# Feeding the residual through TensorE: a second load of x, transposed into the convolution's banks, in place of a DRAM copy

### What does this kernel compute?

```python
x = x + deform_conv(ln_c(x), weight, bias, offset_w, offset_b)   # 3x3, bilinear samples at learned offsets
t = to_tokens(x)                                                 # (4, 4096, 256)
t = t + moe(ln_t(t), router_w, w1, b1, w2, b2)                   # moe(n) = n + top-2 of 8 experts
x = from_tokens(t)
```

### What does the change do?

`resid` is gone, and with it GpSimd's addition, the store in phase A and the load in phase B. In phase B the sync engine loads x once more, channels on partitions, into a tile `xc` (it replaces the tile `xres`). Before the first tap of each of the two PSUM banks TensorE transposes four blocks of 128 x 128 of x into the bank, which starts it (`start=True` on the first block), and all matmuls of the convolution then accumulate (`start=False`). VectorE adds the convolution's bias, broadcast over the tokens, in place of the residual, when it empties a bank. The bias is now loaded at the start of phase B, into a tile that it shares with `b2_sb`.

```diff
@@ sync engine @@
-            sp.dma_start(cbias, bass.AP(conv_b.tensor, 0, [[0, P], [1, C]])).then_inc(s_bias, 16)
...
-                if on(i, 0):
-                    sp.wait_ge(a_res, i + 1)
-                    sp.dma_start(resid[ds(i, 1), :, :].rearrange("a p n -> (a p) n"),
-                                 xres_out[q].rearrange("p j c -> p (j c)")).then_inc(s_res[q], 16)
...
-            def load_resid(i):
-                sp.dma_start(xres[:, :, :].rearrange("p j c -> p (j c)"),
-                             resid[ds(i, 1), :, :].rearrange("a p n -> (a p) n")).then_inc(s_xr, 16)
+            def load_again(i):
+                b, g = i // GPI, i % GPI
+                src = x.rearrange("b (k p) n -> b p k n", p=P)[ds(b, 1), :, :, ds(g * TOK, TOK)]
+                sp.dma_start(xc[:, :, :], src.rearrange("a p k n -> (a p) k n")).then_inc(s_xc, 16)
...
+            sp.wait_ge(s_b2, 1)
+            sp.dma_start(cbias, bass.AP(conv_b.tensor, 0, [[0, P], [1, C]])).then_inc(s_cb, 16)
             sp.wait_ge(s_set, 16 * G)
-            for q in range(2):
-                sp.wait_ge(s_res[q], 16 * (G // 2))
-            load_resid(0)
+            load_again(0)
...
                     load_set(i, 1)
-                    sp.wait_ge(s_ev, 2 * i)
-                    load_resid(i)
...
                     load_set(i + 1, 0)
+                    sp.wait_ge(s_xT, 2 * (i + 1))
+                    load_again(i + 1)
@@ GpSimd, phase A @@
-            def phase_a(i, q, first):
-                pool.wait_ge(a_xt, i + 1)
-                if not first:
-                    pool.wait_ge(s_res[q], 8 * (i - q))
-                pool.tensor_tensor(xres_out[q], xtok[q],
-                                   cbias.rearrange("p (a c) -> p a c", a=1).broadcast_to([P, TILES, C]),
-                                   ALU.add).then_inc(a_res, 1)
@@ ScalarE, phase A @@
-                    if not isinstance(i, int) or i >= 2:
-                        act.wait_ge(a_res, i - 1)
@@ VectorE, evacuate @@
                 if h == 0:
-                    dve.wait_ge(s_xr, 16 * (i + 1))
                     after(dve, s_init, 2 * i)
                 dve.tensor_tensor(x1[:, 2 * h:2 * h + 2, :], bank(2 + h).rearrange("p (j c) -> p j c", c=C),
-                                  xres[:, 2 * h:2 * h + 2, :], ALU.add).then_inc(s_ev, 1)
+                                  cbias.rearrange("p (a c) -> p a c", a=1).broadcast_to([P, 2, C]),
+                                  ALU.add).then_inc(s_ev, 1)
@@ TensorE, conv_pair @@
-                    if t == 0 and j % 2 == 0 and not first:
-                        pe.wait_ge(s_ev, 2 * i + j // 2 - 1)
+                    if t == 0 and j % 2 == 0:
+                        if not first:
+                            pe.wait_ge(s_ev, 2 * i + j // 2 - 1)
+                        pe.wait_ge(s_xc, 16 * (i + 1))
+                        turn(2 + j // 2, [xc[:, k, jj * P:(jj + 1) * P] for jj in (j, j + 1) for k in range(CC)]).then_inc(s_xT, 1)
...
-                                            start=t == 0 and n == 0, stop=t == KK - 1 and n == 5)
+                                            start=False, stop=t == KK - 1 and n == 5, skip_group_check=True)
```

More of the change, by code:

```diff
@@ L52, in build @@
     table_flat = table.rearrange("b y x h (c o) -> (b y x h c) o", o=1)
-    resid = nc.dram_tensor("resid", (G, P, TILES * C), f32, kind="Internal").ap()
     sets = nc.dram_tensor("sets", (G, 2, P, WI), f32, kind="Internal").ap()
@@ L80, in tok4 @@
             return work[:, s:s + 1, :].rearrange("p s (j c) -> p (s j) c", j=TILES)
-        xtok, xnorm, xres_out = [tok4(2), tok4(3)], [tok4(4), tok4(5)], [tok4(6), tok4(7)]
+        xtok, xnorm = [tok4(2), tok4(3)], [tok4(4), tok4(5)]
         offs_sb = work[0:OM, 8, 0:ROWS * PX].rearrange("p (r x) -> p r x", r=ROWS)
@@ L94, in build @@
         stage_e = moe[:, 1:5, :].rearrange("p s n -> p (s n)")
-        xres = sb("xres", [P, TILES, C])
+        xc = sb("xc", [P, CC, TOK])
         tnT_hi = sb("tnT_hi", [P, CC, TOK], f32r)
@@ L104, in build @@
         b1_sb = sb("b1_sb", [P, NE, 2])
-        b2_sb = sb("b2_sb", [3 * NE, C])
+        cbias_sb = sb("cbias_sb", [P, C])
+        cbias, b2_sb = cbias_sb[:, :], cbias_sb[0:3 * NE, :]
         small = sb("small", [P, 380])
@@ L123, in build @@
         comb24 = cst[:, 0:TILES * 3 * NE].rearrange("p (j e) -> p j e", j=TILES)
-        spare = xres[:, :, :].rearrange("p j c -> p (j c)")
+        spare = xc[:, :, :].rearrange("p k n -> p (k n)")
         _, pos, flr, gt, clp, w_hi1, w_lo0 = [spare[:, 72 * n:72 * (n + 1)] for n in range(7)]
@@ L130, in build @@
         samp_flat = samp[:, :, :, :].rearrange("p a q c -> p (a q c)")
-        cbias, zero_sb = samp_flat[:, 0:C], samp_flat[:, C:C + ENTRY]
+        zero_sb = samp_flat[:, C:C + ENTRY]
         sel = cst[0:OM, C_SEL:C_PART].rearrange("p (x o) -> p x o", x=3)
@@ L140, in build @@
         a_t1 = sem("a_t1"); a_xt = sem("a_xt"); a_ve = sem("a_ve"); a_std = sem("a_std"); a_nb = sem("a_nb"); a_xn = sem("a_xn")
-        a_res = sem("a_res"); a_t2 = sem("a_t2"); a_hi = sem("a_hi"); a_lo = sem("a_lo")
+        a_t2 = sem("a_t2"); a_hi = sem("a_hi"); a_lo = sem("a_lo")
         a_oc = sem("a_oc"); a_os = sem("a_os"); a_ot = sem("a_ot"); a_off = sem("a_off"); a_pos = sem("a_pos"); a_set = sem("a_set")
-        s_tab = [sem("s_tab0"), sem("s_tab1")]; s_res = [sem("s_res0"), sem("s_res1")]; s_set = sem("s_set")
+        s_tab = [sem("s_tab0"), sem("s_tab1")]; s_set = sem("s_set")
         s_stage = sem("s_stage"); s_ehi = sem("s_ehi"); s_elo = sem("s_elo")
@@ L148, in build @@
         s_neg = sem("s_neg"); s_slp = sem("s_slp"); s_stat = sem("s_stat"); s_ident = sem("s_ident")
-        s_conv = sem("s_conv"); s_ev = sem("s_ev"); s_xr = sem("s_xr")
+        s_conv = sem("s_conv"); s_ev = sem("s_ev"); s_xc = sem("s_xc"); s_xT = sem("s_xT"); s_cb = sem("s_cb")
         s_ve = sem("s_ve"); s_std = sem("s_std"); s_nb = sem("s_nb"); s_tn = sem("s_tn"); s_tnT = sem("s_tnT")
@@ L342, in _ @@
                     pool.memset(edge.bitcast(f32), 0.0).then_inc(s_zero, 1)
-            pool.wait_ge(s_bias, 16 * 6)
-            def phase_a(i, q, first):
-                pool.wait_ge(a_xt, i + 1)
-                if not first:
-                    pool.wait_ge(s_res[q], 8 * (i - q))
-                pool.tensor_tensor(xres_out[q], xtok[q],
-                                   cbias.rearrange("p (a c) -> p a c", a=1).broadcast_to([P, TILES, C]),
-                                   ALU.add).then_inc(a_res, 1)
[L353 to L357, removed]
             pool.wait_ge(s_tabz, 16 * 4 * B)
@@ L362, in _ @@
                 pool.wait_ge(s_tab[q], 16 * 4 * (G // 2))
-                pool.wait_ge(s_res[q], 16 * (G // 2))
             pool.wait_ge(a_t2, G)
@@ L438, in _ @@
                 if i == O_LAG:
-                    act.wait_ge(s_bias, 16 * 6)
+                    act.wait_ge(s_bias, 16 * 5)
                 phase_a(i, i % 2)
@@ L451, in _ @@
             experts_high(0)
-            act.activation(b2_hi, b2_sb[:, :], ACT.Copy).then_inc(s_b2hi, 1)
+            act.activation(b2_hi, b2_sb, ACT.Copy).then_inc(s_b2hi, 1)
             def first_corner(i, m, first):
@@ L681, in _ @@
                     dve.wait_ge(s_b2hi, 1)
-                    dve.tensor_scalar(b2_sb[:, :], b2_sb[:, :], cst[0:3 * NE, C_PART:C_PART + 1], None,
+                    dve.tensor_scalar(b2_sb, b2_sb, cst[0:3 * NE, C_PART:C_PART + 1], None,
                                       ALU.mult).then_inc(s_b2raw, 1)
@@ L685, in _ @@
                     dve.scalar_tensor_tensor(b2_parts, b2_hi.bitcast(f32), cst[0:3 * NE, C_PART + 1:C_PART + 2],
-                                             b2_sb[:, :], ALU.mult, ALU.add).then_inc(s_b2, 1)
+                                             b2_sb, ALU.mult, ALU.add).then_inc(s_b2, 1)
                 phase_a(i, i % 2)
@@ L858, in phase_b @@
                             add_expert(n, a - A_L2 - 1)
+                    if first and m == LAST_PAIR[1] + 2:
+                        dve.wait_ge(s_cb, 16)
                     if samp_ and m == LAST_PAIR[1] + 2:
```

### What does the profiler show before the change?

How to read it: one execution, slowest core, us unless ns; L and a number is a source line. 1 busy time by engine, 2 the same in 40 slices (tenths; PEclk the granted TensorE clock), 3 DMA queues, 4 the chain that set the end, 5 groups by cost and what they waited for, 6 DMA issues and landing times.

```text
span 3134.2 us, 73433 instructions
## 1 busy us (share of the span) xinstructions
PE 3004.0 (96%) x22688; PEld 2777.5 (89%) x22688; DVE 2832.6 (90%) x7881; ACT 2055.5 (66%) x3818; POOL 1456.9 (46%) x1198
## 2 busy tenths in 40 slices
PE   5886799999999999999999999999999999999998
PEld 5776699999999999999999999999999999999997
DVE  6898999999999999999999999999999999999984
ACT  5554566666766666666667666766666666676664
POOL 3232744545455554454554455444545445544430
PEclk9998999999999999999999999999999999999999
DMA  9997867777777767766767777677767777767750
GB/s 283 283 266 231 316 230 233 231 231 233 230 233 235 230 224 231 236 226 233 232 228 237 232 231 231 226 231 230 232 231 231 232 231 232 234 225 231 233 166 14
DMA packets 248292, 719.81 MB, mean 230 GB/s; under 512 B 41627, under 2 KB 75315, under 8 KB 247867
## 3 DMA queue, kind: packets, MB, share of 16 engines
q0 software_dynamic: 165888, 604.05, 58.8%
q1 hardware_dynamic: 82363, 115.24, 12.0%
HBM read 647.54 MB, written 71.65 MB: 229 GB/s over the span
## 4 chain that ended last, share of the span: by engine, by line
PE 78%; DVE 9%; issue 5%; ACT 4%; SPq 1%; DMA 1%; DVEq 1%; POOL 0%; ACTq 0%
PE ps L971 23%; PE ps L986 21%; PE ps L1002 19%; PE ps L946 9%; DVE samp L699 3%; ACT moe L496 2%; PE ps L1043 2%; PE ps L959 1%; DVE moe L737 1%; PE ps L1055 1%; DVE xres L599 1%; DMA sets<-xres 1%; DVE small L721 1%; ACT h_hi L508 1%; SPq L266 1%
## 5 line engine op out<-in xcount | busy, mean ns | idle before, releaser
L375 POOL DMA_INDIRECT work<-table,set_b x576 | 699.6, 1215 | 680.1 <-DVE samp L699 569.3
L375 POOL DMA_INDIRECT work<-table,set_a x576 | 678.0, 1177 | 705.8 <-DVE samp L699 591.0
L542 ACT ACTIVATE sT_hi<-ps 128x512 fp32r<-128x512 f32 x576 | 343.8, 597 | 808.0 <-PE ps L946 807.9
L971 PE MATMUL ps<-cw,sT_hi 128*128 128x256 f32 x4608 | 864.3, 284 | 0.2 <-ACT sT_lo L469 0.2
L971 PEld LDWEIGHTS ps<-cw,sT_hi 128*128 128x128 f32 x4608 | 745.0, 189 | 44.2 <-DVE sT_lo L705 2.2
L986 PE MATMUL ps<-tnT_hi,big 128*128 128x512 f32 x2048 | 766.8, 415 | 1.8 <-ACT moe L511 1.8
L1002 PE MATMUL ps<-big,h_hi 128*128 128x256 f32 x4096 | 744.7, 280 | 6.1 <-DVE moe L737 6.0
L699 DVE SCALAR_TENSOR_TENSOR samp<-work,set_a,samp 128x256 f32<-128x256 f32 x1728 | 721.4, 477 | 5.0 <-ACT samp L463 1.9
L699 DVE SCALAR_TENSOR_TENSOR samp<-work,set_b,samp 128x256 f32<-128x256 f32 x1728 | 717.9, 478 | 4.2 <-ACT samp L463 1.4
L971 PE MATMUL ps<-cw,sT_lo 128*128 128x256 f32 x2304 | 652.3, 283 | 0.0
L1002 PEld LDWEIGHTS ps<-big,h_hi 128*128 128x128 f32 x4096 | 638.0, 188 | 15.6 <-issue 5.4
(11 more groups left out here) (113 smaller groups left out, 3360.4 us busy)
## 6 DMA issues: line engine op xcount, KB each, us to landing
table<-work SPq DMA_DIRECT2D x128, 256.0 KB, 5.1
work<-in_x SPq DMA_DIRECT2D x32, 512.0 KB, 5.6
resid<-work SPq DMA_DIRECT2D x32, 512.0 KB, 5.7
xres<-resid SPq DMA_DIRECT2D x32, 512.0 KB, 4.4
out<-moe SPq DMA_DIRECT2D x64, 256.0 KB, 2.7
work<-table,set_a POOLq DMA_INDIRECT x576, 5.3
work<-table,set_b POOLq DMA_INDIRECT x576, 5.2
moe<-in_w SPq DMA_DIRECT2D x2, 2048.0 KB, 8.5
```

The costliest lines, as they stand in the source:

```text
L375: pool.indirect_dma_start(out=work[:, n % SLOTS, :], out_offset=None, in_=table_flat, in_offset=bass.IndirectOffsetOnAxis(ap=set_sb[n // H ...
L542: act.activation(sT_hi[:, m % 2, :, :, :].rearrange("p q k n -> p (q k n)"), bank(m % 2), ACT.Copy).then_inc(s_shi, 1)
L971: ins = pe.matmul(ps[:, 2 + j // 2, (j % 2) * C:(j % 2 + 1) * C], h[:, m % 2, q, k, :], cw[:, t, k, part * C:(part + 1) * C], start=t == 0 ...
```

### What were the times without the change?

| what | value |
|---|---|
| three runs | 3134.07, 3135.04, 3135.96 us; median 3135.04 |
| span of the profiled execution | 3134.2 us |
| PE (TensorE) busy | 3004.0 us, 96% |
| DVE (VectorE) busy | 2832.6 us, 90% |
| ACT (ScalarE) busy | 2055.5 us, 66% |
| POOL (GpSimd) busy | 1456.9 us, 46% |
| chain that ended last | PE 78%, DVE 9%, issue 5%, ACT 4% |
| HBM read and written | 647.54 MB and 71.65 MB |
| store of `resid`: 32 of 512 KB | 5.7 us median to landing |
| load of `resid`: 32 of 512 KB | 4.4 us median to landing |
| load of x: 32 of 512 KB | 5.6 us median to landing |

### What happened to the run time?

New time over old: 0.9951, so close to no change.

| what | before | after |
|---|---|---|
| median | 3135.26 us | 3120.89 us |
| lowest to highest | 3134.07 to 3135.96 us | 3116.20 to 3122.25 us |
| span of the profiled execution | 3134.2 us | 3114.4 us |
| store of the last list of phase A issued | 312.1 us | 276.4 us |
| first convolution matmul | 317.9 us | 284.7 us |

The changed kernel takes 0.9951 of the time before, with a 95% interval of 0.9937 to 0.9966: 14.4 us less by the medians. Phase A ends 35.7 us earlier, and each group of phase B takes 0.51 us longer. The profiled execution of the changed kernel was its fastest (3116.2 us), so the two spans differ by more than the medians.

A forecast was written before the change was run, and what follows sets the result against it. The prediction took VectorE, stalled by GpSimd's addition, to be on phase A's loop and TensorE to bound phase B. Its terms, -35 + 28 + 3 = -4 us, gave 3131 us, range 3108 to 3154 us.

The forecast's parts named there:

- Phase A, forecast at -35 us: Phase A: without GpSimd's addition VectorE's cast no longer stalls, 1.1 us gained for each of 32 steps, -35 us.
- the next bound: Phase A without the addition: TensorE's own work, 7.0 us a step, bounds next, with the sync engine's issues close to it.
- DMA's lighter load: Phase A: DMA, 0.90 busy, loses a quarter of its load as well; no time of its own was given.
- Phase B, forecast at +28 us: Phase B: TensorE is the bound, so 64 added lots of four transposes lengthen it by 0.44 us each, +28 us.
- the forecast's -4 us: Whole kernel: sum of -35 us in phase A, +28 us for transposes and +3 us for the first load.
- The first load, forecast at +3 us: Start of phase B: first load of x stands ahead of the first convolution matmul, 3 us of stall.
- The strongest way to the other side: Phase A gives back only 0.5 us a step, a lot costs 0.6 us: -16 + 38 + 3, 3160 us; slower 0.26.

### Why was the prediction right in direction and short in size?

**The main cause.** The kernel became 14.4 us faster because phase A lost two limits at once, and phase B paid less than its transposes cost. In the profiled executions, phase A's last list is stored 35.7 us earlier; phase B gives back 2.5 us ahead of its first convolution matmul and 13.4 us behind it, 0.51 us for each of the 24 groups in its middle.

**Phase A, forecast at -35 us for 1.1 us a step.** The size held: a step went from 7.99 to 6.96 us, and the first convolution matmul comes 33.2 us earlier, 2.5 us of load included. The forecast took GpSimd's addition as the limit, because a VectorE cast beside it took 2.05 us instead of 0.17 us. It named the sync engine's issues as close to the next bound, and gave DMA's lighter load as something that comes along, without a term of its own. One reading was off: the step in which the cast took 0.17 us has an addition too, which held up the small instruction before the cast instead (2.19 us where it took 0.20 us in the step before); the loss of nearly 1.9 us a step stands. The first half is shown: with the addition alone put back into the changed kernel the cast again took 2.05 us, and the time rose by 27.2 us to 3148.05 us. The Trainium skill, "SBUF — State Buffer", section "Who interferes with whom", says that a VectorE cast in a two-port mode and a GpSimd instruction take a shared pair of ports in turn, and that the later one fully blocks. By that rule the trace agrees: the cast took 2.05 us beside an addition of 2.4 us, and 0.18 us in the changed kernel, which has none.

The second half was mis-ranked. With the addition alone taken out of the kernel before, and the store of the tokens left in, VectorE fell from 0.93 to 0.71 busy and the time only by 4.4 us, to 3130.83 us. The second limit, right beside the first, was the sync engine's queue of DMA issues: in a stretch of phase A of that run the chain of waits lies on this queue from end to end, a step took 7.84 us, and VectorE waited about 2 us in it for a list that was issued late. The store fills the queue in two ways. Its 16.8 MB make the other issues longer: a table store's took 0.99 us with it and 0.82 us in the changed kernel. And it takes a place of its own. The bytes are enough alone: the whole store, issued by ScalarE instead, made the changed kernel 39.4 us slower, with the table stores' issues at 1.02 us. The place looks like the smaller part: a quarter of the store, at its old place, made a step 0.28 us longer and the kernel 8.5 us slower, and left the table stores' issues at 0.82 us.

So the forecast's sum came out, partly by luck, because the change takes both limits away; removing the addition alone, on which the forecast's reasoning rested, gains only 4.4 us. TensorE's 7.0 us a step, forecast as the next bound, fits the measured 6.96 us, with TensorE busy 0.97 of the time. But in a stretch of phase A of the changed kernel the chain lies on the sync engine's issues for 24% and on the landing of lists for 19%, and on TensorE's four largest lines for 16%, so TensorE is one of several limits there.

**Phase B, forecast at +28 us: the step that failed.** The forecast read 994.5 us busy in 1000 as "each added transpose lengthens it". The price of a lot of four transposes was right, 0.44 us: made twice, they lengthened the group by 0.45 us for each further lot, and the time by 25.7 us. But the group grew only by 0.51 us for two of them, not by 0.88 us. Before, TensorE was not the bound all through the group. Its weight loads waited three times in a group for VectorE's blended samples, 0.24 to 0.32 us each, and at the first of these waits the chain comes from VectorE. The busy share shows little of this: ahead of one such wait the recorded matmuls end only 0.1 us before the next weight load starts, while the loads had stood still for 0.32 us. The first bank's lot falls some 3 us ahead of that wait. It delays TensorE but not VectorE's blend, so the samples are there when TensorE comes: this wait is gone in the changed kernel, and the chain stays on TensorE there. With the second bank's lot left out the group took 86.77 us, 0.14 us more than before, with the same wait gone; the second lot cost 0.37 us on top. So some 0.3 us of the first bank's lot were absorbed. The other two waits are no such room: they don't lie on the chain, and with the lots doubled they stayed as they were. At 0.51 us for each of 32 groups the term would be 16.4 us, and phase B behind its first convolution matmul measured 13.4 us; so the forecast's 28 us was 12 to 15 us too high. In the profiled executions, this term makes 14.6 of the 15.8 us by which the forecast's -4 us missed their -19.8 us.

**The first load, forecast at +3 us.** The first convolution matmul follows the last list by 8.2 us instead of 5.7 us: +2.5 us, 1.58 us of it a wait of TensorE for x. That held.

**What stays open.** The parts were read from the profiled executions, and there they add up: -35.7 + 2.5 + 13.4 us makes -19.8 us, the difference of the two spans. The medians say -14.4 us; the profiled execution of the changed kernel was the fastest of its four, which lie 6 us apart, and the traces don't tell what the others lost.

**The strongest way to the other side** had phase A give back only 0.5 us a step because another loop takes over at once. That is the way it goes when only one of the two limits is taken away: the addition removed alone gave 0.15 us a step. The change removed both.

### What carries over to other kernels?

Where two engines or queues are both near their full share in a stage, take each away alone, in thought at least, and ask what the stage would run at then: here either limit alone held a step near 8 us, and only both together were worth 1 us a step. Count a queue of DMA issues as such an engine: with the store in, it waited for nothing in phase A, and each of its issues took longer. A busy share of 99% is no proof that each added instruction costs its price: look for the short waits in front of the weight loads, and then for the chain of waits at each of them. Here one wait of 0.32 us lay where VectorE set the pace, and it took up most of a lot's price; two others of 0.25 us lay off the chain and took up nothing. Feeding a residual through TensorE's accumulation instead of memory cost 0.45 us per lot of four 128 x 128 blocks where TensorE had no slack, against 0.5 MB less to store per group.

### What did the runs show of the hardware?

A lot of four float32 transposes of 128 x 128 keeps TensorE from its next matmul for 0.35 us, 0.09 us each, although each is recorded at 272 ns: they overlap. The Trainium skill, "TensorE: Matmul & The Clock Gate", section "PE-mode transpose", gives about 275 ns for a 128 x 128 bf16 transpose within a kernel. The recorded length of 272 ns in this trace, in float32, agrees with it. An estimate from that page's figure for 256 of them would be 70 us; doubling the lots measured 25.7 us, and for transposes that follow one another the measurement decides.

The median time from issue to landing of a table store of 256 KB, in phase A, went with the traffic of the DMA engines and not with who issued the other store: it was 5.1 us before, 5.2 us with the store but without the addition, 5.6 us with the store issued by ScalarE, 4.0 us with the addition and no store, and 4.2 us in the changed kernel, which has neither. The time that the sync engine took to issue such a store, on average from 120 to 250 us, went the same way: 0.95 us before, 0.99 us with the store but without the addition, 1.02 us with the store issued by ScalarE, 0.75 us with the addition and no store, and 0.82 us in the changed kernel. The DMA engines moved 259 to 269 GB/s in the three with the store, and 204 and 227 GB/s in the two without.

A VectorE cast of 128 x 72 float32 beside a GpSimd addition of 128 x 1024 float32 took 2.05 us, until the addition ended, and 0.18 us without one.
